# Attention on one core: TensorE's side work between the scores and the values of a step

### Which function is being tuned?

```
x = x + 0.5 * ffn(layernorm(x))
x = x + attn(layernorm(x))
x = x + 0.5 * ffn(layernorm(x))

# attn
q = rms_norm(proj(Wq), qn_w); k = rms_norm(proj(Wk), kn_w); v = proj(Wv)
scores = einsum('bhnd,bhmd->bhnm', q, k) * Dh ** -0.5
out = einsum('bhnm,bhmd->bhnd', softmax(scores), v)
return out @ Wo.T
```

### Which lines change?

In each step the side work is issued behind the scores and ahead of the values, where it was issued behind the values.

```diff
                         scores(K, c)
+                        fills(pl, pl.blocks[K + 1], c)
                         s = BT * K + c - LAG
                         if s >= 0:
                             values(s // BT, s % BT)
-                        fills(pl, pl.blocks[K + 1], c)
```

### What does the profiler show before the change?

The page is one execution under the profiler, slowest core; times in us unless marked ns, Lnnn a source line. Parts: engine busy times, 40 slices in busy tenths (PEclk is TensorE's granted clock), DMA queues, the critical chain, the costliest instruction groups (busy, mean ns, idle before and its releaser), DMA issues.

```text
span 895.5 us, 16523 instructions
## 1 busy us (share of the span) xinstructions
PE 789.0 (88%) x5457; PEld 421.2 (47%) x5457; DVE 464.5 (52%) x1749; ACT 750.8 (84%) x1028; POOL 334.7 (37%) x403
## 2 busy tenths in 40 slices
PE   4499899999689998999898989998889789999993
PEld 3378788888212222222222222322122278888883
DVE  7866422578566576235554554343533466522355
ACT  3348788866599999999999999999999758888882
POOL 2767777646401210102000111000670625776443
PEclk9999999999899999999999999999999979999998
DMA  7623433321110000000000000032111112432543
GB/s 235 159 78 94 124 94 86 118 68 41 50 38 11 1 1 1 1 1 1 1 1 1 1 1 2 1 116 74 39 55 29 40 39 66 127 94 78 160 126 101
DMA packets 65097, 52.77 MB, mean 59 GB/s; under 512 B 7846, under 2 KB 58839, under 8 KB 65008
## 3 DMA queue, kind: packets, MB, share of 16 engines
q1 hardware_dynamic: 55920, 34.73, 14.5%
q0 software_dynamic: 9088, 16.94, 5.8%
HBM read 29.56 MB, written 23.90 MB: 60 GB/s over the span
## 4 chain that ended last, share of the span: by engine, by line
PE 49%; ACT 28%; issue 12%; DVE 8%; DMA 1%; SPq 1%; POOL 1%; ACTq 0%; POOLq 0%; DVEq 0%
ACT arena L1423 27%; PE psum L1504 14%; PE psum L1519 12%; PE psum L1619 7%; PE psum L1605 3%; PE psum L1538 3%; PE psum L1581 2%; PE psum L1483 2%; PE psum L1492 2%; PE psum L1576 1%; PE psum L1549 1%; DVE prod L1315 1%; PE psum L1544 1%; POOL chosen_y L821 0%; SPq L745 0%
## 5 line engine op out<-in xcount | busy, mean ns | idle before, releaser
L1423 ACT ACTIVATE arena<-psum 128x1024 f32<-128x1024 f32 x512 | 472.9, 1141 | 12.9 <-PE psum L1605 12.7
L1619 PE MATMUL psum<-arena,V 128*16 128x512 f32 x2048 | 269.9, 599 | 0.6 <-ACT arena L1423 0.5
L813 POOL DMA_INDIRECT sorted_x<-XN,dest x128 | 124.1, 969 | 144.8 <-DVE dest L974 107.6
L1396 ACT ACTIVATE arena<-psum,arena 128x256 f32<-128x256 f32 x312 | 138.2, 474 | 29.7 <-PE psum L1504 29.3
L1504 PE MATMUL psum<-arena 128*128 128x256 f32 x624 | 151.3, 386 | 1.0 <-DVE arena L1063 0.6
L1519 PE MATMUL psum<-arena 128*128 128x256 f32 x624 | 148.6, 381 | 0.0
L1605 PE MATMUL psum<-weights 32*128 32x512 f16 x1024 | 101.4, 386 | 50.7 <-ACT arena L1423 45.0
L821 POOL DMA_INDIRECT chosen_y<-own,y_at x108 | 105.8, 979 | 74.7 <-DVE own L1070 49.5
L1504 PEld LDWEIGHTS psum<-arena 128*128 128x128 f32 x624 | 114.6, 194 | 15.9 <-issue 2.0
L1519 PEld LDWEIGHTS psum<-arena 128*128 128x128 f32 x624 | 113.3, 191 | 13.0
L1605 PEld LDWEIGHTS psum<-weights 32*128 32x128 f16 x1024 | 25.9, 91 | 193.2 <-ACT arena L1423 169.3
(11 more groups left out here) (176 smaller groups left out, 761.2 us busy)
## 6 DMA issues: line engine op xcount, KB each, us to landing
xs<-sorted_x SPq DMA_DIRECT2D x78, 130.0 KB, 2.3
weights<-in_L_ffn_W_dram SPq DMA_DIRECT2D x2, 2048.0 KB, 9.3
weights<-in_L_ffn_W_dram SPq DMA_DIRECT2D x16, 256.0 KB, 6.6
weights<-chosen_y SPq DMA_DIRECT2D x4, 1024.0 KB, 5.6
sorted_x<-zeros SPq DMA_DIRECT2D x23, 130.0 KB, 2.9
X<-in_L_attn_x_dram SPq DMA_DIRECT2D x8, 256.0 KB, 4.3
sorted_x<-XN,dest POOLq DMA_INDIRECT x128, 2.3
weights<-chosen_y SPq DMA_DIRECT2D x1, 2048.0 KB, 8.6
```

What stands on the lines that cost most here:

```text
L813: pool.indirect_dma_start(xs_dram, bass.IndirectOffsetOnAxis(ap=dest[:, k, i:i + 1], axis=0), XN[:, i, :], None).then_inc(scattered[G.g], 16)
L1396: act.activation(hid[:, N % 2, c, :], bank[c][:, 0:ST], ACT.Relu, bias=wbuf[:, N % 2, B1_AT + c:B1_AT + c + 1]).then_inc(relu_done, 1)
L1423: act.activation(probs[:, u % PSLOTS, :], psum[:, at:at + 2, :].rearrange("p b n -> p (b n)"), ACT.Exp, scale=UNSCALE).then_inc(exp_done, 1)
L1619: mm = pe.matmul(bank[6][32 * j:32 * j + VW, :], V[:, b % 2, c, 4 * g + j, :], probs[:, u % PSLOTS, j % 2 * 512:(j % 2 + 1) * 512], start= ...
```

### What were the times without the change?

| | before |
|---|---|
| time, median of 3 runs | 896.32 us (894.04 to 896.55) |
| profiled execution: its time, its span | 897.29 us, 895.5 us |
| TensorE matmul busy | 789.0 us (88%) |
| ScalarE busy | 750.8 us (84%) |
| VectorE busy | 464.5 us (52%) |
| chain that ended last, by engine | PE 49%, ACT 28%, issue 12%, DVE 8% |
| exponentials (L1423), all 512 | first at 230.6, last at 709.8 us; 12.7 us of waiting for the scores (L1605) ahead of them |
| the same, from 262 us on | 3.0 us of waiting, 15 times |
| window 430 to 530 us: busy | PE 91.16, ACT 99.14, DVE 53.88, granted clock 1.00 |

### Did it help?

New time over old: 1.0154, so slower.

| | after |
|---|---|
| time, median of 4 runs | 909.48 us (908.95 to 912.92); before beside it 895.48 us |
| ratio to before | 1.0154, 95% interval 1.0139 to 1.017 |
| profiled execution: its time, its span | 909.49 us, 907.7 us |
| TensorE matmul busy | 788.9 us (87%) |
| ScalarE busy | 752.6 us (83%) |

The kernel is slower by 14.0 us. The engines do the same work; the exponentials, on which the attention stage hangs, start their last one 13.7 us later.

What follows compares the result with a forecast made beforehand. ScalarE's exponential was taken to bound the kernel. Waits of 6.9 us (nine blocks), 3.3 (router blocks) and 0.8 (first block) sum to 11 us, of which some reserve may swallow one: 906.5 us, range 901 to 911.

Steps and rivals of the forecast that it cites:

- ScalarE bounds the stage: Attention, 430 to 530 us: ScalarE's exponentials are busy 99.14 of 100 us, so TensorE moves win almost nothing and cost ScalarE's waiting.
- The wait in step 2: Nine blocks with input transposes in step 1: the transpose of the sums waits for both copies, 0.77 us each, 6.9 us.
- Router work in step 1 of five blocks: Five more blocks with side work in step 1: estimated at 1.1 us twice, 0.4 to 0.5 twice, 0.2 once, 3.3 together.
- The first block: Turns wait for VectorE's stack, and values of 1.05 us now stand between turn and next scores: about 0.8 us once.
- Most side items keep their spacing: Side work outside step 1: most items only slide one group of values earlier, keep their spacing and cost nothing.
- The way to the other side: Earlier side work ends ScalarE's fifteen small waits (3.0 us after 262 us), copies ready in time: 893 us; chance of faster 0.03.
- a reserve: Some reserve, place not named, may swallow one of the 11 us summed.

### Why was the prediction right, and which terms were too small?

The main cause: attention works in 32 blocks of 8 steps, and in 14 of them TensorE has a side item in step 1. Issued ahead of the values it delays the last values of the block before; VectorE then copies their sums (bank 6, 0.69 us) and only after that empties the side item's bank 7 (0.41 us for input transposes), and the next side item, which needs both, stands directly behind the scores of step 2 with nothing to hide the wait. Both swaps are needed for the whole of it: in nine of these blocks it was 0.70 us each with the full change, 0.33 with the side work of step 1 alone put back behind the values (902.53 us beside 897.12), and 0.37 with that of step 1 alone ahead of them (902.09 beside 897.12). With the new order in steps 1 and 2 alone, and not in the first block, the kernel took 906.68 us beside 896.73. From the end of the first block on it lost 11.1 us to the last exponential, where the full change lost 11.7; the later steps cost nothing but 0.6 us in block 3.

**ScalarE bounds the stage, and what it waits reaches the end.** Right. The last exponential starts 13.7 us later. The waits of the exponentials for scores rose from 12.7 to 24.6 us; 1.8 us more came from the exponentials' busy time (472.9 to 474.7), since a pair that stands alone takes 1.94 us where two in an unbroken run take 1.86.

**The wait in step 2, 0.77 us a block, nine blocks, 6.9 us.** Right in mechanism, and 0.70 us a block, 6.3 in all. TensorE stands idle for 0.66 us ahead of the transpose of the sums where there was no wait; it is a tenth less than reckoned, as the scores of step 2 ended 0.48 us behind the values (514.19 and 513.71 in block 18) where 0.37 was put down. The view of that transpose after the change:

```profile
its engine sat idle before it (us, times) until:
  DVE xa L1146: 14.6, 18
```

It adds the idle times of the matmuls and of the weight loads, so the 18 are nine waits of 0.66 and nine of 0.96 us. Emptying bank 7 ahead of the copy of bank 6 on VectorE brought the wait to 0.42 us and the block to 0.43, and the kernel to 906.61 us beside 897.12: both copies count. The Trainium skill, Perfetto Trace Analysis, section Optimizing Tensor Performance (Matmuls), says that independent groups should rotate through different PSUM banks so that the emptying of one overlaps the next group. The trace agrees as far as it goes: all side items share bank 7, and its emptying is the last thing waited for; no run here gave them several banks. The Trainium skill, TensorE: Matmul & The Clock Gate, section Architectural detail: the array is 16× 32×32, not 1× 128×128, says that VectorE's queue is strictly first in, first out. That agrees with the input transposes that ended at 512.73 and were emptied at 514.39 us, behind the copy of bank 6.

**Router work in step 1 of five blocks, put at 1.1 us twice, 0.4 to 0.5 twice and 0.2 once, 3.3 together.** Too small: 4.7 us. The prediction gave no working for these figures and did not say which belongs to which block. Blocks 24 and 25, whose item is emptied by a copy of 0.69 us, cost 1.15 us each, which meets the 1.1. The other three, 23, 26 and 30, cost 0.66, 0.98 and 0.71, 2.35 together where 1.1 was put down. TensorE's idle time ahead of the transpose of the sums was 0.58, 1.08, 1.08, 1.01 and 0.65 us in blocks 23 to 26 and 30, each within 0.1 us of what its block cost: here too nearly the whole wait reached the end. In block 26 VectorE has three short copies (0.16, 0.28 and 0.28 us) behind that of bank 6:

```profile
638.92 0.66 PE L1549 MATMUL psum<-ident,oT 128*128 128x128 f32 x4 [1.01 <-DVEq L1198]
```

Block 24 after the change:

```profile
605.37 0.69 DVE L1095 COPY oT<-psum 128x512 f32<-128x512 f32 x1 [7.69 <-PE psum L1619]
...
605.98 0.68 DVE L1177 COPY own<-psum 128x512 f32<-128x512 f32 x1
606.71 0.66 PE L1549 MATMUL psum<-ident,oT 128*128 128x128 f32 x4 [1.08 <-DVE own L1177]
...
608.71 1.94 ACT L1423 ACTIVATE arena<-psum 128x1024 f32<-128x1024 f32 x2 [0.85 <-PE psum L1605]
```

**The first block, 0.8 us once.** Too small: 1.85 us in the profiled execution. With that block alone in the old order the shift at its end was 0.23 us. Over the profiled executions of all kernels it was 0.2 to 0.7 us with the old order there and 1.5 to 2.2 with the new one, so the order costs about 1.4 (an estimate from these means, with the kernel before counted at 0). The values of 1.05 us were reckoned at the full clock, but the first ones ran at the low one. Before the change:

```profile
236.43 1.86 PE L1619 MATMUL psum<-arena,V 128*16 128x512 f32 x8
238.22 0.62 PE L1544 MATMUL psum<-ident_h,stack 128*128 128x128 f16 x8
```

and after:

```profile
238.17 1.01 PE L1544 MATMUL psum<-ident_h,stack 128*128 128x128 f16 x8 [1.52 <-DVE stack L1136]
239.11 1.91 PE L1619 MATMUL psum<-arena,V 128*16 128x512 f32 x8
...
240.95 0.61 PE L1605 MATMUL psum<-weights 32*128 32x512 f16 x4
241.50 1.03 PE L1544 MATMUL psum<-ident_h,stack 128*128 128x128 f16 x8
241.60 1.94 ACT L1423 ACTIVATE arena<-psum 128x1024 f32<-128x1024 f32 x2 [2.98 <-PE psum L1605]
```

Before, the first values (1.86 us) ran while TensorE had to wait for VectorE's stack anyway. Now they stand behind the turn of queries and keys and ahead of the scores, and TensorE comes to the full clock later: the windows of 234 to 240 and 240 to 246 us (columns: window, its length, busy time and instructions of PE, PEld, DVE, ACT and POOL, granted clock, DMA share, GB/s), before

```profile
234.00:240.00 6.00, 5.06 (x40) 1.71 (x40) 3.74 (x10) 3.08 (x4) 2.36 (x5) 0.66 0.53 175
240.00:246.00 6.00, 4.25 (x48) 1.52 (x44) 4.30 (x12) 4.52 (x6) 0.00 (x0) 1.00 0.00 0
```

and after

```profile
234.00:240.00 6.00, 3.39 (x28) 1.81 (x28) 3.54 (x10) 2.43 (x3) 2.48 (x5) 0.50 0.56 175
240.00:246.00 6.00, 5.24 (x48) 1.70 (x40) 3.68 (x11) 3.88 (x4) 0.00 (x0) 0.80 0.00 0
```

have a granted clock of 0.66 and 1.00, and of 0.50 (1.2 of 2.4 GHz) and 0.80. In the second window it was 0.95 to 1.00 in every profiled execution with the old order in this block, and 0.72 to 0.80 in every one with the new order. How much of the cost is the clock and how much the order itself was not taken apart. The Trainium skill, TensorE: Matmul & The Clock Gate, section What's actually happening, says that the low clock is the default state and that activity lifts it. The trace of before agrees: TensorE was busy 1.01 of the 6 us up to 234 us, the granted clock was 0.66 in the 6 us behind that, and it rose to 1.00 as TensorE went on working.

**"Most side items keep their spacing, so they cost nothing."** True but for block 3, which cost 0.65 us and, with the new order in steps 1 and 2 alone, 0.06. There VectorE works through other items between the copy of bank 6 and the emptying of the sums' transposes, so the next side item waits 0.53 us:

```profile
287.25 0.26 DVE L1160 RECIPROCAL osum<-psum 128x16 f32<-128x16 f32 x1
287.55 0.29 DVE L1161 TENSOR_TENSOR xt<-psum,osum 128x128 f32<-128x128 f32 x1
...
287.89 0.44 PE L1535 MATMUL psum<-ident,XN 128*128 128x128 f32 x2 [0.53 <-DVE xt L1161]
```

The spacing of two side items is kept by the change, but not the distance of a side item from work that doesn't move with it.

**The way to the other side, 893 us,** by earlier side work ending ScalarE's fifteen small waits from 262 us on, did not come: they rose to 41 (3.0 to 13.0 us), and no block became shorter by more than 0.1 us.

The sum was 11 us, the exponentials shifted by 13.5 against the first one, and the median by 14.0 (909.48 after 895.48). The 2.5 us between sum and shift are 1.4 from the router blocks, 1.05 from the first and 0.65 from block 3, less 0.6 from the nine. The forecast of 906.5 took off up to one of the 11 for a reserve; no run shows such a reserve, and 909.48 lies in the upper part of the range.

### What carries over to other kernels?

In an engine's program that is fixed in order, work between a producer and what waits for its result is cover: before swapping two items, follow the chain across the other engine and back, with everything that stands in that engine's queue, and see what is left between. Count it in the places where the engine has no reserve; where a small wait of the bounding engine stands in the trace already, nearly the whole of a new wait reached the end here (0.66 us of idle TensorE became 0.70 us a block). And a change of order in only some steps can make a new seam, a place where two uses of one bank stand next to each other. With the old order in steps 1 and 2 and the new one behind them, two uses of bank 7 came to stand 0.4 us apart and cost up to 0.42 us in most blocks, 905.76 us beside 896.72, where about 898 had been expected. So half a change is not always half the cost, and only the half without such a seam tells what the whole is made of.

### What did the runs show of the hardware?

The exponential of 128x1024 costs more behind a gap: 16 in a row took 14.86 us, a pair alone 1.94 us against 1.86 for two of the sixteen, so each break costs about 0.08 us beyond the gap that the profile shows. With 26 more waits the busy time rose by 1.8 us (472.9 to 474.7), which no row of waits contains.

TensorE's clock at the start of attention varied between executions: in 234 to 240 us it was 0.50 to 0.66 in all eight traces, and the same first block came out 0.2 to 0.7 us apart from the kernel before with the order unchanged. So some tenths of a us in that block are not to be read as the effect of an edit.
